# Issue tables of a Mamba and mixture-of-experts kernel, laid out anew

## The edit

It replaces the issue tables, for the inner iterations and for the last one: the step behind which each side piece is issued, the order of the pieces within an engine, the PSUM bank of each TensorE piece, and the waits that `BESIDE` gives the drives. No operation is added or taken away in the source; table loads of ScalarE are inserted wherever the function changes from one instruction to the next (Silu, Gelu, Ln, Exp). `SP_SIDE` and the tables `DVE_PRE` stay as they are.

```diff
-PE_SIDE = {0: "convB0/1 ybB0/0 convB1/1 ybB1/0", 1: "out/0 xdB/1 attT/0 dtB0/1 dtB1/0", 2: "zB0/0", 5: "zB1/1 ln2T/1", 7: "ln1T/0", 9: "gr0/0 hid0a/1 router/0 hid0b/0 deB0/1 deB1/0 gr1/0", 10: "hid1a/1", 11: "hid1b/0", 12: "eo0/0 eo1/1 gr2/0 hid2a/0", 16: "gr3/1 hid2b/1 ybF0/0 ybF1/0 convF0/1 convF1/0 zF0/1 zF1/0", 17: "xdF/1 hid3a/0", 18: "hid3b/1", 21: "dtF0/1 dtF1/0", 22: "eo2/1 eo3/0 hid4a/1 hid4b/0 hid5a/1 hid5b/0", 25: "eo4/1", 26: "eo5/0 deF0/1 deF1/0 hid6a/1 hid6b/0 hid7a/1 hid7b/0 eo6/1 eo7/0"}
-ACT_SIDE = {1: "gbnow", 3: "uB0", 4: "yB0 uB1 yB1", 6: "att xdB dtB0 dtB1", 7: "spBexp", 8: "xn2", 9: "zB0 zB1", 10: "xn1", 11: "mod2 mod1 uDB gr0", 12: "raw0a spBadd raw0b spBln", 13: "deB0 gapexp", 14: "deB1 gr1 gelu0 gelu1a gelu1b", 16: "gr2 comb0", 18: "raw2a gr3 raw2b", 19: "yF0 gelu2 yF1", 21: "uF0 uF1 zF0 zF1", 23: "xdF gelu3a gelu3b", 24: "dtF0 dtF1", 25: "spFexp", 26: "spFadd", 27: "uDF raw4a raw4b gelu4 gelu5a gelu5b", 29: "spFln", 30: "deF0", 31: "deF1 raw6a raw6b gelu6 gelu7a gelu7b"}
+PE_SIDE = {0: "convB0/0 convB1/1 ybB0/0 ybB1/0", 1: "out/0 xdB/1 attT/0 dtB0/0", 2: "zB0/0 dtB1/1 gr0/0", 7: "ln2T/1 zB1/0", 8: "ln1T/0", 9: "hid0a/1 hid0b/0 router/1", 10: "deB0/1 deB1/0", 11: "gr1/0 hid1a/1 hid1b/0", 12: "hid2a/1", 13: "eo0/0", 14: "gr2/0", 15: "eo1/1 gr3/0", 16: "hid2b/0 ybF0/1 ybF1/0 convF0/1 convF1/0 zF0/1 zF1/0 xdF/1", 19: "hid3a/0", 20: "hid3b/1", 21: "dtF0/0 eo2/1 dtF1/0", 23: "eo3/0 hid4a/1 hid4b/0 hid5a/1", 25: "hid5b/0", 26: "eo4/1 eo5/0 deF0/1 deF1/0 hid6a/1 hid6b/0 hid7a/1 hid7b/0 eo6/1 eo7/0"}
+ACT_SIDE = {2: "gbnow", 4: "uB0 yB0 yB1", 6: "uB1 att xdB dtB0", 8: "zB0 gr0 xn2 dtB1", 9: "mod2 xn1 zB1", 11: "spBexp mod1 raw0a spBadd raw0b", 12: "spBln", 14: "deB0 deB1 gapexp gelu0 gelu1a gelu1b", 16: "gr1 raw2a gr2", 17: "comb0", 18: "raw2b gr3", 19: "yF0 uDB", 20: "yF1 uF0", 21: "uF1 zF0", 22: "zF1 xdF", 23: "gelu2 gelu3a", 24: "gelu3b dtF0", 26: "dtF1 spFexp spFadd", 27: "raw4a raw4b gelu4", 28: "gelu5a spFln gelu5b uDF", 30: "deF0 deF1 raw6a raw6b gelu6 gelu7a gelu7b"}
-DVE_SIDE = {3: "ln1", 5: "res", 10: "route", 14: "recip", 16: "comb1", 25: "comb2 comb3", 27: "comb4", 28: "comb5", 31: "comb6 comb7"}
-POOL_SIDE = {5: "finish", 8: "root", 12: "gap", 15: "duB weigh", 31: "duF"}
-BESIDE = {0: "2+", 1: "2", 2: "3+", 3: "2", 4: "3", 5: "3+", 6: "1", 7: "2", 8: "3", 9: "2", 11: "3+", 12: "2", 13: "2", 14: "3+", 16: "1+", 18: "2+", 19: "2", 20: "1+", 22: "1+", 23: "2", 24: "3", 26: "1", 28: "1", 31: "3"}
+DVE_SIDE = {5: "ln1 res", 11: "route", 15: "recip", 17: "comb1", 24: "comb2", 25: "comb3", 28: "comb4 comb5", 31: "comb6 comb7"}
+POOL_SIDE = {3: "finish", 8: "root", 14: "gap", 15: "duB", 17: "weigh", 31: "duF"}
+BESIDE = {0: "1", 1: "2+", 2: "3", 3: "2", 4: "2", 5: "2+", 7: "2+", 8: "3", 9: "3", 12: "3", 13: "2+", 16: "3", 17: "3", 18: "1", 19: "2", 20: "3", 22: "3+", 23: "3", 24: "3", 27: "2+", 28: "3", 29: "3", 30: "3+", 31: "3+"}
-PE_LAST = {0: "convB0/1 ybB0/0 convB1/1 ybB1/0", 1: "out/0 xdB/1 attT/0 dtB0/1 dtB1/0", 2: "zB0/0", 5: "zB1/1 ln2T/1", 9: "hid0a/1 router/0 hid0b/0 deB0/1 deB1/0", 10: "hid1a/1", 11: "hid1b/0", 12: "eo0/0 eo1/1", 14: "hid2a/0", 16: "hid2b/0 ybF0/0 ybF1/1", 17: "hid3a/0", 18: "hid3b/0 eo2/1", 20: "eo3/0 hid4a/0", 21: "hid4b/0", 23: "hid5a/1", 24: "hid5b/0", 25: "tyb0/y0 eo4/0", 27: "tout0/y0 eo5/1 tatT0/y0 hid6a/0", 28: "hid6b/0 hid7a/1 tln0/y0 hid7b/0", 31: "eo6/0 trt0/y0 eo7/1 th00/0"}
-ACT_LAST = {1: "gbnow", 3: "uB0", 4: "yB0 uB1 yB1", 6: "att xdB dtB0 dtB1", 7: "spBexp", 8: "xn2", 9: "zB0 zB1", 10: "spBadd", 11: "mod2 uDB", 12: "raw0a raw0b spBln", 13: "deB0 deB1 gapexp", 14: "gelu0 gelu1a gelu1b", 16: "comb0", 17: "raw2a raw2b", 18: "yF0", 20: "gelu2 yF1 gelu3a", 21: "gelu3b", 24: "raw4a", 26: "raw4b gelu4 gelu5a gelu5b", 27: "ty0", 29: "tatt0 raw6a", 30: "raw6b", 31: "txn0 gelu6 gelu7a gelu7b tmod0"}
+PE_LAST = {0: "ybB0/1 convB0/0", 2: "ybB1/0 convB1/1 out/0 xdB/1 attT/0 dtB0/1 dtB1/0", 3: "zB0/1", 7: "zB1/1 ln2T/0", 8: "hid0a/1", 9: "router/1 deB0/0 hid0b/1 hid1a/1 deB1/0 hid1b/1 hid2a/0", 12: "eo0/0", 14: "eo1/0", 16: "hid2b/1 ybF0/0", 17: "hid3a/1", 18: "ybF1/1", 19: "hid3b/1", 20: "eo2/0", 21: "eo3/1", 22: "hid4a/0 hid4b/1 hid5a/0", 24: "hid5b/1", 25: "tyb0/0 eo4/y0 eo5/0 tout0/y0 hid6a/0 tatT0/y0 hid6b/y0 hid7a/1 eo6/y0 tln0/0 hid7b/1", 26: "trt0/y0", 27: "eo7/0", 31: "th00/0"}
+ACT_LAST = {1: "gbnow", 4: "uB0 yB0", 6: "yB1 uB1", 8: "att xdB dtB0 dtB1 xn2", 9: "zB0", 10: "spBexp zB1 mod2 spBadd", 11: "raw0a", 12: "spBln", 13: "deB0 raw0b", 14: "gelu0 gelu1a deB1 uDB raw2a", 15: "gapexp gelu1b", 16: "comb0", 18: "raw2b", 19: "gelu2", 21: "gelu3a yF0 yF1", 22: "gelu3b", 24: "raw4a raw4b", 25: "gelu4 gelu5a", 27: "ty0 gelu5b tatt0", 28: "raw6a raw6b gelu6", 29: "gelu7a txn0", 31: "tmod0 gelu7b"}
-DVE_LAST = {5: "res", 10: "route", 14: "recip", 16: "comb1", 21: "comb2", 22: "comb3", 26: "comb4", 28: "comb5", 29: "tres0", 31: "comb6 tra0 comb7"}
-POOL_LAST = {5: "finish", 8: "root", 12: "gap", 15: "duB", 16: "weigh", 31: "troot0"}
+DVE_LAST = {6: "res", 11: "route", 14: "recip", 16: "comb1", 23: "comb2 comb3", 26: "comb4 comb5", 27: "tres0", 29: "comb6", 31: "tra0 comb7"}
+POOL_LAST = {3: "finish", 8: "root", 13: "gap", 15: "duB", 16: "weigh", 30: "troot0"}
```

## The program it belongs to

```python
def mamba_dir(x, ...):                       # run forward and on the flipped sequence
    xi, z = split(x @ inW.T)
    u = silu(causal_conv4(xi) + convB)
    dt, Bm, Cm = split(u @ xpW.T)            # 8, 16, 16 columns
    delta = softplus(dt @ dtW.T + dtB)
    # for each step of time: h = h * exp(delta * A) + (delta * u) * B ; y = sum_n h * C
    return ((y + u * Dp) * silu(z)) @ outW.T

h = layernorm(x) * (1 + ca) + sa             # x: 16 sequences x 256 tokens x 128
x = x + ga * 0.5 * (mamba_fwd(h) + flip(mamba_bwd(flip(h))))
h = layernorm(x) * (1 + cb) + sb
top = top_k(h @ router_w.T, 2)               # 8 experts
x = x + gb * sum_of_2(softmax(top) * (gelu(h @ w1[e]) @ w2[e]))
```

## Baseline

| what | before |
|---|---|
| median of 3 executions | 1177.96 us (1175.21 to 1183.32) |
| the profiled execution | 1173.59 us, span 1171.8 us |
| VectorE busy | 88% |
| TensorE busy | 79% |
| ScalarE busy | 76% |
| GpSimd busy | 64% |
| ScalarE table loads ahead of a decay (L833) | 77 |
| ScalarE table loads ahead of a Gelu (L905) | 28 |
| a scan that waited 0.72 us for a drive, start | 509.94 us, and again 919.54 us, three iterations later |

### One profiled run, no edit

The page is one execution under the profiler, slowest core; times in us unless marked ns, Lnnn a source line. Parts: engine busy times, 40 slices in busy tenths (PEclk is TensorE's granted clock), DMA queues, the critical chain, the costliest instruction groups (busy, mean ns, idle before and its releaser), DMA issues. The chain is left out here.

```text
span 1171.8 us, 16894 instructions
## 1 busy us (share of the span) xinstructions
PE 926.3 (79%) x5128; PEld 694.6 (59%) x5128; DVE 1027.9 (88%) x953; ACT 894.5 (76%) x1363; POOL 752.4 (64%) x444
## 2 busy tenths in 40 slices
PE   6657858888877878789888888778787898886778
PEld 4456554746556555656657475565556566575567
DVE  1688999899999998999989899899999999898964
ACT  5775747979777986988779787779869887787643
POOL 1486676865678566775677656785667756766520
PEclk9777879899989999799988999899997999987899
DMA  4344344335354435444343353544344443444300
GB/s 176 116 123 132 119 144 144 120 98 163 119 152 123 133 116 144 129 121 138 110 145 128 99 163 115 150 127 131 116 141 130 125 136 110 143 128 127 99 28 10
DMA packets 82520, 145.58 MB, mean 124 GB/s; under 512 B 8880, under 2 KB 17328, under 8 KB 82352
## 3 DMA queue, kind: packets, MB, share of 16 engines
q1 hardware_dynamic: 82480, 145.08, 40.6%
HBM read 141.90 MB, written 3.15 MB: 124 GB/s over the span
## 5 line engine op out<-in xcount | busy, mean ns | idle before, releaser
L1481 POOL TENSOR_TENSOR drive<-du,b_sb 128x1024 f32<-128x1024 f32 x240 | 587.2, 2470 | 314.3 <-DVE hc L1134 263.5
L1119 DVE TENSOR_TENSOR_SCAN state<-decay,drive 128x1024 f32<-128x1024 f32 x256 | 579.6, 2277 | 38.4 <-ACT decay L833 25.7
L833 ACT ACTIVATE decay<-delta,amat 128x510 f32<-128x510 f32 x480 | 309.4, 681 | 87.0 <-DVE state L1119 85.9
L1134 DVE TENSOR_TENSOR hc<-state,c_sb 128x2048 f32<-128x2048 f32 x120 | 323.8, 2699 | 9.7 <-PE yT L461 9.7
L461 PE MATMUL yT<-wt,hc 128*128 128x128 f32 x1920 | 267.4, 301 | 52.2 <-DVE hc L1134 52.2
L461 PEld LDWEIGHTS yT<-wt,hc 128*128 128x128 f32 x1920 | 248.6, 157 | 82.0 <-DVE hc L1134 52.6
L559 PE MATMUL bank<-h2T,wt 128*128 128x512 f32 x224 | 125.4, 669 | 39.4 <-DVE acc L1174 22.6
L410 PE MATMUL bank<-hT,wconv 128*128 128x512 f32 x256 | 126.8, 646 | 10.9 <-ACT u L762 10.9
L565 PE MATMUL bank<-wt,g 128*128 128x128 f32 x896 | 109.7, 280 | 13.0 <-ACT g L911 12.4
L565 PEld LDWEIGHTS bank<-wt,g 128*128 128x128 f32 x896 | 105.1, 195 | 21.6 <-ACT g L911 20.5
L833 ACT ACT_TABLE_LOAD x77 | 98.8, 1283 | 1.3
(11 more groups left out here) (212 smaller groups left out, 1195.6 us busy)
## 6 DMA issues: line engine op xcount, KB each, us to landing
b_sb<-bc_rows SPq DMA_DIRECT2D x256, 256.0 KB, 3.8
c_sb<-bc_rows SPq DMA_DIRECT2D x256, 256.0 KB, 3.6
wt<-wpack SPq DMA_DIRECT2D x1, 2304.0 KB, 11.2
x_in<-x_l SPq DMA_DIRECT2D x8, 256.0 KB, 3.8
x<-x_l SPq DMA_DIRECT2D x7, 256.0 KB, 2.9
out_l<-acc SPq DMA_DIRECT2D x7, 256.0 KB, 3.0
bc_rows<-xdbl SPq DMA_DIRECT2D x16, 64.0 KB, 2.4
wt<-wpack SPq DMA_DIRECT2D x1, 966.0 KB, 6.2
```

What stands on the lines that cost most here:

```text
L833: nc.scalar.activation(seqs(decay, r)[:, k, :, here], delta[:, d, k, :].rearrange("p (b t) -> p b t", b=CB)[:, :, here], ACT.Exp, scale=am ...
L1119: nc.vector.tensor_tensor_scan(state[:, n % SB, :][:, rng], decay[:, n % DRING, :][:, rng], drive[:, r, :][:, rng], 0.0, ALU.mult, ALU.add ...
L1134: nc.vector.tensor_tensor(hc[:, n % HB:n % HB + 2], state[:, n % SB:n % SB + 2, :].rearrange("p j (k c) -> p j k c", k=ND), c_sb[:, n % CR ...
L1481: nc.gpsimd.tensor_tensor(seqs(drive, r), du[:, d].rearrange("p k (b t) -> p k b t", b=CB), b_sb[:, r, :].rearrange("p (b t) -> p b t", b= ...
```

## Expected

VectorE was taken to set the pace of a 136.5 us inner iteration. With 5 us gained and 4 lost, each iteration saves 1 us, 6 us over six, giving 1172 us, range 1146 to 1200.

## Measured

The edit cost 9.3% of the run time.

| | before | after |
|---|---|---|
| median | 1176.86 us (4 executions, 1175.21 to 1183.32) | 1285.97 us (4 executions, 1284.92 to 1286.82) |
| ratio | 1 | 1.093, 95% interval 1.0903 to 1.0958 |
| span of the profiled execution | 1171.8 us | 1283.1 us |
| an inner iteration | 136.5 us | 153.6 us |
| scan 17 ended to scan 31 started | 56.1 us | 70.7 us |

The change made the kernel 9.3% slower, 109 us: some 17 us in each inner iteration (from the first residual to the last the six take 1119.2 - 195.4 = 923.8 us, where before they took 1012.9 - 194.1 = 818.8), the rest in the first and the last one. The page after has these rows where the earlier trace rows has its own; columns as there. There are 22 loads more ahead of decays, 66 more in all (1429 - 1363), the products are stretched a little less, and the scans wait 105.3 us in total, where the page before has 38.4.

What follows compares the result with a forecast made beforehand.

Steps and rivals of the forecast that it cites:

- eight loads per iteration: ScalarE, inner iteration: 14 clusters between decays instead of 11, so eight table loads more at 1.28 us, about 10 us.
- ScalarE's idle time: ScalarE, inner iteration: some 20 us idle, so the added loads fit on average but not locally.
- the size of the loss in that stretch: End of scan 17 to start of scan 31: 4 us lost per iteration, as scans' waits for decays.
- The sum of pieces, loads and decays there: ScalarE between scans 17 and 31: about 43 us of pieces and loads plus 13 decay pairs, 59 to 61 us.
- the two scans that were to wait: VectorE: scans 29 and 31 wait for decays, together the 4 us lost per iteration.
- The prediction's strongest way to the other side: ScalarE-bound steps also wait for TensorE's banks: 4 us more per iteration, about 1196 us; slower by over 1% had 0.30.
- The gain of 5 us in the rest of the iteration: Inner iteration elsewhere: residual and transposes' waits, later route and less product stretch gain 5 us.
- The wait of the transposes at step 6: Step 6: the transposes' wait of 1.59 us shrinks, with dtB1 and zB0 behind the sums.
- that at the routing: Inner iteration: the later route saves about 0.5 us.
- The residual was said to be covered by ln1: VectorE, step 5: the residual follows ln1, which covers its wait of 1.30 us.
- The stretch of the products: VectorE products slowed beside a GpSimd drive: new rules of the drives remove some 2 us per iteration.
- the first and the last iteration are unchanged: Last iteration and ending taken as unchanged; the gain was counted over six iterations.

## Looking back

### Why the prediction was wrong

The prediction was 1172 us (1146 to 1200), with inner iterations 1 us shorter; the kernel took 1286 us, with inner iterations 17 us longer. The main cause of the loss is the table loads of ScalarE: the new layout adds 66 of them and, above all, leaves no room for the 1.28 us of each. With every load between the steps taken out (Silu, Gelu and Ln computed as Identity, which is not the same computation; one execution each) the new layout ran in 1131.9 us and the old one in 1155.6 us; with the loads they take 1286.0 and 1176.9. The loads cost the new layout 154 us and the old one 21.

Names used below: gelu3b and gelu5b are the Gelu of the second half of experts 3 and 5, on ScalarE. eo2 and eo5 are the outputs of experts 2 and 5, on TensorE, and comb3 and comb5 are the sums in which VectorE adds the share of an expert. uB1 and zB1 are Silu pieces, xn1 is a normalization, and att scales what the residual adds; all are ScalarE's.

- That scattering the Silu, Gelu and Ln pieces adds eight loads per iteration at 1.28 us was right (30 against 22 in an iteration); the six iterations and the first and last one have 66 more. ScalarE's idle time was put at some 20 us an iteration and was 24.8 (busy 111.7 of 136.5), so that they fit on the average was right, and that they don't fit between scans 17 and 31 too.
- The step that failed is the size of the loss in that stretch. It was put at 4 us; it measured 14.6 (70.7 us against 56.1). The sum of pieces, loads and decays there, 59 to 61 us, was good: ScalarE was busy 62.0 us of the 70.7. But it was taken as the length of the stretch, as if ScalarE never waited, and it was idle for 8.7 us there (6.2 us before the change). Most of that it waited for TensorE, which had waited for ScalarE: TensorE could fill bank 1 with eo2 only when gelu3b had read it, and the change put gelu3b, 0.60 us of work, behind two loads and a decay. eo2 waited 3.49 us, then ran at half the clock (below), and comb3 came 3.75 us late; eo5 came so behind gelu5b, and comb5 4.29 us late. Scan 31, one of the two scans that were to wait, did (3.37 us); scan 29 did not, and scan 24 did (3.17 us).
- That the loads cause this term is shown by the old kernel with these pieces scattered and nothing else moved. It took 1263.3 us, 88 more, and 69.9 us in the stretch; scattered, but without loads, it took 1155.0 us, as much as unscattered without loads (1155.6), and 56.0 us in the stretch. The new layout without loads took 57.4 us there. So the order itself is harmless, and the loads in it make it dear. How much of the 14.6 us is due to the late gelu3b and gelu5b, and how much to other late pieces, is not shown: with these pieces grouped again in the changed kernel VectorE's waits for shares of experts fell from 57.3 to 2.1 us in total, but the stretch still took 67.2 us in an iteration, now with waits of 3.85 us before scan 22 and 7.13 us before scan 31.
- The prediction's strongest way to the other side was waits for TensorE's banks behind gelu5b. That was the right kind of mechanism, but it was priced at 4 us an iteration and 1196 us, too little as well, and it was taken for the less likely case. The sizing stopped at the sum of one engine.
- The gain of 5 us in the rest of the iteration didn't come: that part grew from 80.4 to 82.9 us. The wait of the transposes at step 6 (1.59 us) and that at the routing (0.5 us) did go. The residual was said to be covered by ln1 before it; its wait grew from 1.30 to 2.32 us. The product that it reads stands on TensorE behind one that waited 2.14 us for uB1, which ScalarE now computes, with a load, directly ahead of att. The stretch of the products shrank by 58 ns each (2699 to 2641 ns), 0.9 us an iteration where 2 were forecast. And two losses were not counted: scan 10 waits 4.49 us, as zB1 stands alone between two loads behind xn1 in step 9 (without loads it waits 1.60 us), and scan 15 waits 1.92 us.
- That the first and the last iteration are unchanged was nearly right with loads: 1 us more before the first residual (195.4 us against 194.1) and 5 us more behind the last one (163.9 us against 158.9). Without loads the new tables gain there: 144.1 us against 159.8 behind the last one. That is the gain which the loads hide.
- The number of loads is not the whole of it. With ScalarE's second half grouped again in the changed kernel, which leaves 14 loads more than before, it still took 1257.7 us; the same kernel without loads took 1150.1. So 182 loads at the new places cost 108 us, and 168 at the old places 21. The same 168 cost 50 us when only TensorE's order was the new one (1255.2 us with them, 1205.1 without). How the remaining loss is shared among single places (steps 9, 14, 21 and 30) was not tried.
- TensorE's new order is no separate cause in the whole change, though alone beside the old tables it cost 78 us (1255.2 us). 49.5 of these stay when the loads are taken out: a mismatch with ScalarE's old steps. In the whole change VectorE waits 0.8 us in total for shares of experts once the loads are gone. The new tables of TensorE and ScalarE together, with all others as before, took 1299.9 us, so the rules of the drives and the other steps lose nothing; with the tables of the last iteration they give about 14 us back.

### What to carry to other kernels

Where an engine has to switch tables between the paced work, count the switches of an order by walking it, and give each cluster its two loads in the place where it stands: an order that was 24 us faster without loads lost 154 us to them here. Don't take the busy sum of one engine as the length of a stretch in which two engines hand buffers to each other; follow one buffer (who reads it last, what stands before that reader) through the new order. If you try one table alone, of several that were laid out together, you may measure a mismatch (78 us here, 49.5 of them without any load): run it also with the suspected cost removed before you blame it.

### What the runs showed of the hardware

- A load costs its own 1.28 us and nothing beside it that the trace shows: after the change a decay ends at 508.89, the load starts at 508.90 and the next activation at 510.19. The rows, from ScalarE's timeline:

```profile
506.37 2.52 ACT L833 ACTIVATE decay<-delta,amat 128x510 f32<-128x510 f32 x4
508.90 1.28 ACT L768 ACT_TABLE_LOAD   x1
510.19 0.60 ACT L768 ACTIVATE szT<-bank 128x512 f32<-128x512 f32 x1
```

The Trainium skill, "ScalarE: Activation LUTs", section "What ACT_TABLE_LOAD costs", has 1283 ns for the load, which this trace has too, and some 1.38 us of drain beside it for each switch; the drain is not to be seen here, and the measurement decides. Its section "Rules for kernel authors" says to group functions by table set and do all of one set before switching. By that rule the scattering would cost, and the runs agree: 88 us with loads, nothing without.

- After idle time TensorE can run slower. After 3.49 us of waiting for gelu3b its granted clock was 0.50 (1.2 GHz) from 582.1 to 589 us, and the 16 matmuls of an expert took 3.78 us; at 591.1 the clock was 1.00 (2.4 GHz) again, and 16 took 1.95 us. The 16 transposes at 587.90 took 3.35 us, where 16 at 596.17 took 1.91. After waits of 2.44 and 1.65 us for gelu5a and gelu5b it was the same: 3.77 us at 0.50. So here a late piece of ScalarE cost TensorE its lateness and 1.8 us more on the next 16 matmuls. Not every wait did: behind one of 1.82 us at 621.07 the clock stayed at 1.00, and 32 matmuls took 3.83 us. The Trainium skill, "TensorE: Matmul & The Clock Gate", section "Part 1: The HAM clock gate", describes a clock that is halved when TensorE was idle and restored by activity; the trace agrees, with 0.50 and 1.00.
